# Recommender kernel: the last two tiles back in the loop, and the pair products packed, turned, copied and projected in three chunks

## The chip, the cores and the metric

One core of one Trainium2 chip runs the whole kernel. The metric is device time in microseconds. Before the change three runs gave 515.98, 517.83 and 518.05 us, median 517.83 us.

## The reference

A batch of 2048 rows goes through three dense layers, 26 embedding rows are looked up for each, all pairs of the 27 vectors are multiplied, and the dense output with the 351 pair products is projected to 512 columns:

```python
h = jax.nn.relu(dense @ W0 + b0)          # 13 -> 512
h = jax.nn.relu(h @ W1 + b1)              # 512 -> 256
b_mlp_out = h @ W2 + b2                   # 256 -> 128
emb = jax.vmap(lambda tbl, idx: tbl[idx])(emb_tables, emb_indices)   # 26 tables, 6250 x 128
T = jnp.concatenate([b_mlp_out[:, None, :], sparse], axis=1)         # (2048, 27, 128)
Z = jnp.einsum('bnd,bmd->bnm', T, T)
Z_flat = Z[:, row, col]                   # upper triangle, 351 values
return jnp.concatenate([b_mlp_out, Z_flat], axis=1) @ Wp + bp        # (2048, 512)
```

Everything is float32.

## The kernel before, in words

The batch is cut into 16 tiles of 128 rows. A step handles two tiles, s=0 and s=1, which share one pass of the dense layers; there are 8 steps. The engines run five separate programs that meet only at semaphores, each in the order in which it is written.

- GpSimd (L239 to L258) is one straight line of indirect DMAs. Each fetches one table's rows for one tile: 25 tables for an even tile, 24 for an odd one, whose table 23 SyncE fetches row by row (L226 to L237). Before a tile's gathers it waits until TensorE has transposed the tile two before, whose buffer it reuses (L250).
- The 26th table is not gathered. It stays in SBUF as 50 cuts of 125 rows, and for a step VectorE compares the indices with each cut's row numbers (`hot_set`, five comparisons a set, L499 to L507) and TensorE multiplies the 0/1 matrices with the cuts (`hot_rows`, L274 to L284, one matrix multiply a cut, seen as two instructions). Half of a step's 50 cuts are done ahead, in the step before it, between the other work of its tiles.
- For a tile TensorE transposes 25 gathered blocks in seven groups, k=0 to 6, of four tables and a last one (L324), and VectorE and ScalarE copy them in turns into `vecT`. Then come 128 small products of 27 by 27 into `gram_ps` (L336) and the dense part of the projection (L341).
- The rest of a tile is a chain that goes from engine to engine: VectorE turns `gram_ps` into `prod` (L552); ScalarE appends 13 wrapped rows (L432), packs all 351 pairs in one copy (L439); TensorE turns three blocks of 117 into `pair_ps` (L348); VectorE copies all three (L554); TensorE projects them (L358); ScalarE copies the result (L443) and issues its store (L445).

A function `step(i, more)` writes this for TensorE, ScalarE and VectorE. It stands in a loop over steps 0 to 6 (`more` true) and once more behind the loop for step 7 (`more` false), where the work ahead for a next step is left out.

Of the kernel before, what the change touches and what calls it, by code (L numbers as in the profile page):

```python
# [19 lines left out]
def recommender_kernel(nc, dense, indices, w0, b0, w1, b1, w2, b2, tables, wp, bp, out):  # L20
# [4 lines left out]
    ACT = mybir.ActivationFunctionType  # L25

    P = 128
# [52 lines left out]
    with ctx:  # L80
# [25 lines left out]
        hot_raw = sb("hot_raw", [P, BATCH], i32)  # L106
        hot_row = sb("hot_row", [P, STEPS, SLOTS, P])
        hot_table = sb("hot_table", [CUT, CUTS, D])
        hot = sb("hot", [P, RING * SET, SLOTS * P])
        near_raw = hot[0:1, 0:BATCH // (SLOTS * P), :].rearrange("a r c -> a (r c)").bitcast(i32)  # L110
        dense_sb = sb("dense_sb", [P, TILES, FEATURES])
        denseT = sb("denseT", [FEATURES + 1, TILES * P])
        features = sb("features", [FEATURES + 1, SLOTS * P])
# [147 lines left out]
        def _(pe):  # L261
# [43 lines left out]

            def step(i, more):

                for s in range(SLOTS):
                    for k in range(GROUPS):
                        g = GROUPS * s + k  # L310
                        if s == 0:
                            mlp_block(i, k)
                            if k < SETS - AHEAD:
                                hot_rows(i, (AHEAD + k) * SET, (AHEAD + k + 1) * SET)
                        elif more:
# [24 lines left out]
                    pe.wait_ge(wp_loaded, 16 * (2 + len(WP_LOADS)))  # L340
                    pe.matmul(out_ps[:, :], vecT[s][:, :, 0], wp_mlp[:, :], start=True, stop=False)  # L341
                    if s == 0 and more:
                        hot_rows(i + 1, 0, BESIDE - 1)
                    elif more:
# [5 lines left out]
                    if s == 0 and more:  # L350
                        hot_rows(i + 1, BESIDE - 1, BESIDE)
                    elif more:
                        hot_rows(i + 1, AHEAD * SET - 1, AHEAD * SET)
                    pe.wait_ge(ones_ready, 2)
                    pe.wait_ge(pairs_copied, SLOTS * i + s + 2)
                    for c in range(CHUNKS):
                        k = PAIRS + (c == CHUNKS - 1)
                        mm = pe.matmul(out_ps[:, :], pairT[0:k, c, :], wp_pair[0:k, c, :],  # L358
                                       start=False, stop=(c == CHUNKS - 1))
                    mm.then_inc(projected, 1)  # L360

            with pe.Fori(0, STEPS - 1) as i:
                step(i, True)
            step(STEPS - 1, False)

        @block.scalar
        def _(act):
# [41 lines left out]

            def step(i, more):  # L410
                for s in range(SLOTS):
                    for k in range(GROUPS):
# [3 lines left out]
                        if g % 2:  # L416
# [4 lines left out]
                                           trans_ps[1][:, 0:m, :], ACT.Copy).then_inc(copied_act, 1)  # L421
                        if s == 1 and k == 2 and more:
# [8 lines left out]
                    act.wait_ge(turned, SLOTS * i + s + 2)  # L431
                    act.activation(prod[:, N:N + HALF, N - HALF:N], prod[:, 0:HALF, N - HALF:N], ACT.Copy)\  # L432
                        .then_inc(wrapped, 1)
                    act.wait_ge(wrapped, SLOTS * i + s + 1)

                    first = prod[:, 1, 0:1]
                    src = bass.AP(tensor=first.tensor, offset=first.offset,
                                  ap=[list(first.ap[0]), [Q + 1, N], [Q, HALF]])
                    act.activation(pairs[:, :, :].rearrange("p c (r k) -> p (c r) k", k=HALF), src, ACT.Copy)\  # L439
                        .then_inc(packed, 1)  # L440
                    act.wait_ge(projected, SLOTS * i + s + 1)
# [4 lines left out]
                                  out_sb[s][:, :]).then_inc(stored[s], 16)  # L446

            with act.Fori(0, STEPS - 1) as i:
                step(i, True)
            step(STEPS - 1, False)  # L450
            for s in range(SLOTS):
# [3 lines left out]
        def _(dve):  # L455
# [54 lines left out]
            dve.wait_ge(cut_ready, 1)  # L510
            raw = hot_raw[:, :].rearrange("q (p i s) -> q i s p", i=STEPS, s=SLOTS)
            for k, (a, b) in enumerate(((0, 1), (1, 4), (4, STEPS))):
                part = hot_row[:, a:b, :, :]
                under = scratch[:, 0:(b - a) * SLOTS * P].rearrange("q (i s p) -> q i s p", s=SLOTS, p=P)
                dve.tensor_scalar(part, raw[:, a:b, :, :], last_row, floor, ALU.min, ALU.max).then_inc(hot_step, 1)
                dve.wait_ge(hot_step, 3 * k + 1)
                dve.tensor_scalar(under, part, zero, wrap, ALU.is_lt, ALU.mult).then_inc(hot_step, 1)
                dve.wait_ge(hot_step, 3 * k + 2)
                dve.tensor_tensor(part, part, under, ALU.add).then_inc(hot_step, 1)
                dve.wait_ge(hot_step, 3 * k + 3)  # L520
                if k == 0:
                    for q in range(RING):
                        hot_set(0, q)
# [3 lines left out]
            dve.memset(gram_ps[:, :, :], 0.0).then_inc(gram_zeroed, 1)  # L527
            def step(i, more):
                for s in range(SLOTS):
                    for k in range(GROUPS):  # L530
# [10 lines left out]
                        if s == 0 and k <= 2:  # L541
                            hot_set(i, AHEAD + RING + k)
                        if s == 0 and 3 <= k <= 4 and more:
                            hot_set(i + 1, k - 3)
                        if s == 1 and k in (0, 2, 3) and more:
                            hot_set(i + 1, {0: 2, 2: 3, 3: 4}[k])
                        if s == 1 and k == 5 and more:
                            hot_set(i + 1, AHEAD)
# [9 lines left out]
            with dve.Fori(0, STEPS - 1) as i:  # L558
                step(i, True)
            step(STEPS - 1, False)  # L560


# [25 lines left out]
```

## Time and profile before

| what | value |
|---|---|
| median of three runs | 517.83 us |
| the profiled execution's own time | 517.87 us |
| its span, first to last instruction | 515.8 us |
| TensorE busy | 436.2 us (85%) |
| GpSimd busy | 373.1 us (72%) |
| VectorE busy | 220.6 us (43%) |
| ScalarE busy | 119.8 us (23%) |
| mean granted TensorE clock | 0.946 of full speed |

The granted clock has two levels in this trace: 1.00 is 2.4 GHz, 0.50 is 1.2 GHz; a stretch with a value between holds some of each. Busy time counts an engine's operations only: time that a sequencer spends issuing is not in it. The times of single instructions are of the profiled execution, whose own time is 0.04 us above the median.

### The profile page before, as it was taken

What the parts mean: (1) busy time and instruction counts of PE and PEld (TensorE: products, weight loads), DVE (VectorE), ACT (ScalarE), POOL (GpSimd) and SP (SyncE); (2) the same over time, 40 slices, a digit from 0 to 9 for tenths busy, and PEclk for the clock granted to TensorE, in tenths of its full rate; (3) what the DMA queues carried; (4) which work ended last, traced back from release to release, by engine and by line L of the source; (5) the groups of instructions that cost most, each with busy time, mean ns of one, the idle gap of its engine ahead of it and who ended that gap; (6) DMA issues with size and microseconds to landing.
All of it is one profiled execution on the core that took longest, in us unless ns stands there. A gap on an engine that the chain in (4) does not pass through costs nothing.

```text
span 515.8 us, 15614 instructions
## 1 busy us (share of the span) xinstructions
PE 436.2 (85%) x5728; PEld 320.0 (62%) x5728; DVE 220.6 (43%) x519; ACT 119.8 (23%) x197; POOL 373.1 (72%) x400
## 2 busy tenths in 40 slices
PE   4499795898979989898979889898979886897736
PEld 2378573576756767486756767585757765576333
DVE  7965343263544425263543425453544435251211
ACT  3002221122212322122212322122312322122221
POOL 6777777777777777777777777777777777777730
PEclk9789897999999999899999999999999999999666
DMA  9973343333334343433434343333434333343420
GB/s 239 243 136 53 55 79 52 73 59 52 72 54 73 53 75 54 73 55 53 75 52 77 52 72 56 71 55 57 73 52 75 52 75 52 54 76 55 67 38 22
DMA packets 23330, 36.92 MB, mean 72 GB/s; under 512 B 11824, under 2 KB 13744, under 8 KB 23183
## 3 DMA queue, kind: packets, MB, share of 16 engines
q0 software_dynamic: 12544, 25.72, 33.2%
q1 hardware_dynamic: 5492, 4.84, 4.0%
q10 hardware_dynamic: 5276, 6.13, 3.7%
q8 instruction: 11, 0.18, 0.1%
q14 instruction: 7, 0.06, 0.0%
HBM read 32.45 MB, written 4.19 MB: 71 GB/s over the span
## 4 chain that ended last, share of the span: by engine, by line
PE 38%; POOL 26%; issue 14%; SPq 14%; DVE 3%; ACT 3%; DMA 1%; POOLq 0%; ACTq 0%; DVEq 0%
POOL rows L255 26%; PE hot_ps L281 15%; PE gram_ps L336 7%; SPq L236 6%; PE out_ps L358 6%; PE trans_ps L324 4%; SPq L223 4%; PE mlp_ps L299 3%; PE mlp_ps L296 2%; DVE prod L552 2%; SPq L231 2%; ACT pairs L439 1%; PE pair_ps L348 1%; DVE pairT L554 1%; SPq L216 1%
## 5 line engine op out<-in xcount | busy, mean ns | idle before, releaser
L255 POOL DMA_INDIRECT rows<-in_L_rec_emb_tables_dram,row_idx x392 | 372.2, 950 | 121.5 <-issue 119.0
L281 PE MATMUL hot_ps<-hot,hot_table 125*128 125x256 f32 x800 | 201.8, 391 | 9.0 <-DVE hot L504 9.0
L281 PEld LDWEIGHTS hot_ps<-hot,hot_table 125*128 125x128 f32 x800 | 147.3, 194 | 47.5 <-issue 27.4
L504 DVE TENSOR_SCALAR hot<-hot_row,cut_row 125x256 f32 (+1 forms) x400 | 124.7, 377 | 38.1 <-PE hot_ps L281 35.5
L536 DVE COPY vecT<-trans_ps 128x512 f32<-128x512 f32 (+1 forms) x56 | 59.4, 1061 | 136.1 <-PE trans_ps L324 134.4
L420 ACT ACTIVATE vecT<-trans_ps 128x512 f32<-128x512 f32 (+1 forms) x56 | 60.4, 1079 | 107.1 <-PE trans_ps L324 105.0
L336 PE MATMUL gram_ps<-vecT 128*27 128x27 f32 x4096 | 58.5, 198 | 26.4 <-issue 8.1
L324 PE MATMUL trans_ps<-ident,rows 128*128 128x128 f32 x400 | 63.6, 278 | 15.5 <-DMA rows<-in_L_rec_emb_tables_dram,row_idx 9.4
L336 PEld LDWEIGHTS gram_ps<-vecT 128*27 128x27 f32 x4096 | 48.7, 108 | 40.6 <-issue 23.9
L324 PEld LDWEIGHTS trans_ps<-ident,rows 128*128 128x128 f32 x400 | 51.0, 144 | 28.0 <-issue 11.2
L358 PE MATMUL out_ps<-wp_pair,pairT 117*128 117x512 f32 (+1 forms) x96 | 51.4, 676 | 4.5 <-DVE pairT L554 4.5
L552 DVE STREAM_TRANSPOSE prod<-gram_ps 128x864 f32<-128x864 f32 x16 | 17.3, 1083 | 78.3 <-PE gram_ps L336 78.3
L358 PEld LDWEIGHTS out_ps<-wp_pair,pairT 117*128 117x128 f32 (+1 forms) x96 | 19.0, 212 | 29.1 <-issue 20.5
L299 PE MATMUL mlp_ps<-h,w_sb 128*128 128x256 f32 x128 | 30.3, 379 | 0.0
L401 ACT ACTIVATE h<-mlp_ps 128x256 f32<-128x256 f32 x32 | 12.8, 400 | 68.7 <-PE mlp_ps L296 62.5
L432 ACT ACTIVATE prod<-prod 128x169 f32<-128x169 f32 x16 | 5.5, 345 | 99.6 <-DVE prod L552 99.6
L443 ACT ACTIVATE out_sb<-out_ps 128x512 f32<-128x512 f32 x16 | 9.6, 597 | 74.2 <-PE out_ps L358 74.2
L299 PEld LDWEIGHTS mlp_ps<-h,w_sb 128*128 128x128 f32 x128 | 23.1, 190 | 2.5
L348 PE MATMUL pair_ps<-ident,pairs 128*117 128x128 f32 x48 | 10.1, 323 | 14.8 <-ACT pairs L439 14.8
L296 PE MATMUL mlp_ps<-features,w_sb 14*128 14x256 f32 x64 | 22.2, 426 | 0.0
L341 PE MATMUL out_ps<-wp_mlp,vecT 128*128 128x512 f32 x32 | 22.0, 774 | 0.2
L554 DVE COPY pairT<-pair_ps 117x384 f32<-117x384 f32 x16 | 8.9, 558 | 31.0 <-PE pair_ps L348 31.0
(42 smaller groups left out, 108.3 us busy)
## 6 DMA issues: line engine op xcount, KB each, us to landing
rows<-in_L_rec_emb_tables_dram SPq DMA_DIRECT2D x1024, 0.5 KB
rows<-in_L_rec_emb_tables_dram,row_idx POOLq DMA_INDIRECT x392, 2.5
out_dram<-out_sb ACTq DMA_DIRECT2D x16, 256.0 KB, 2.8
hot_table<-in_L_rec_emb_tables_dram SPq DMA_DIRECT2D x5, 560.0 KB
hot_raw<-in_r_emb_indices_dram ACTq DMA_DIRECT2D x1, 1024.0 KB, 7.0
w_sb<-in_L_rec_W_dram ACTq DMA_DIRECT2D x1, 512.0 KB
wp_pair<-in_L_rec_Wp_dram SPq DMA_DIRECT2D x14, 26.0 KB
hot_table<-in_L_rec_emb_tables_dram SPq DMA_DIRECT2D x5, 65.0 KB
```

The lines of the kernel that those rows point to most:

```text
L236: sp.dma_start(rows[ROW_SLOT][first + p:first + p + 1, BY_ROW, :].bitcast(u8), table_bytes[:, bass.ds(start, ROW_BYTES)]).then_inc(near_ga ...
L255: pool.indirect_dma_start(out=rows[s][:, n, :], out_offset=None, in_=table_rows, in_offset=bass.IndirectOffsetOnAxis(ap=row_idx[:, n, t:t ...
L281: mm = pe.matmul(hot_ps[:, 0:SLOTS * P], hot_table[:, c, :], hot[0:CUT, c % (RING * SET), :], start=(c == 0), stop=(c == CUTS - 1))
L296: mm = pe.matmul(dst, w0_sb[:, c * P:(c + 1) * P], features[:, :], start=True, stop=True)
L299: mm = pe.matmul(dst, w1_sb[:, k, (c - K0) * P:(c - K0 + 1) * P], h0[:, k, :], start=(k == 0), stop=(k == K0 - 1))
L324: mm = pe.transpose(trans_ps[g % 2][:, n % GROUP, :], rows[s][:, n, :], ident[:, :])
L336: mm = pe.matmul(gram_ps[Q * j:Q * j + N, g // 16, (g % 16) * N:(g % 16 + 1) * N], v, v, start=True, stop=True)
L358: mm = pe.matmul(out_ps[:, :], pairT[0:k, c, :], wp_pair[0:k, c, :], start=False, stop=(c == CHUNKS - 1))
L420: act.activation(vecT[s][:, :, 1 + GROUP * k:1 + GROUP * k + m].rearrange("d b n -> d n b"), trans_ps[1][:, 0:m, :], ACT.Copy).then_inc(co ...
L504: made = dve.tensor_scalar(hot[0:CUT, (q % RING) * SET + k, :], hot_row[0:CUT, bass.ds(i, 1), :, :].rearrange("q i s p -> q (i s p)"), cut ...
L536: dve.tensor_copy(vecT[s][:, :, 1 + GROUP * k:1 + GROUP * k + m].rearrange("d b n -> d n b"), trans_ps[0][:, 0:m, :]).then_inc(copied_dve, 1)
L552: dve.transpose(prod[:, 0:N, :], src).then_inc(turned, 1)
```

## The change

Three things are changed.

1. Step 7 is run in the same loop as the others. The work ahead for a step 8 that doesn't exist is therefore done too: 25 cuts on TensorE, 7 sets of comparisons on VectorE, one copy of features on ScalarE. `hot_row` and `denseT` are made longer so that there is something to read, and `hot_row`'s new part is set to zero at the start.
2. ScalarE packs nine rows of `prod` at a time into a chunk of 117 pairs. The first chunk needs no wrapped rows and is packed ahead of them.
3. Each chunk is turned into a PSUM bank of its own (`pair_ps` and the two banks of `gram_ps`), copied by itself, and projected by itself. Each hand-over is a semaphore count of its own.

The diff, cut:

```diff
-        hot_row = sb("hot_row", [P, STEPS, SLOTS, P])
+        hot_row = sb("hot_row", [P, STEPS + 1, SLOTS, P])
...
-        denseT = sb("denseT", [FEATURES + 1, TILES * P])
+        denseT = sb("denseT", [FEATURES + 1, (TILES + SLOTS) * P])
...
-        pair_ps = ps("pair_ps", [P, CHUNKS + 1, P])
+        pair_ps = ps("pair_ps", [P, 512])
+        turn_ps = [pair_ps[:, 0:P], gram_ps[:, 0, 0:P], gram_ps[:, 1, 0:P]]
...
+            with pe.Fori(0, STEPS) as i:
...
-                    pe.wait_ge(packed, SLOTS * i + s + 1)
-                    for c in range(CHUNKS):
-                        mm = pe.transpose(pair_ps[0:PAIRS, c, :], pairs[:, c, :], ident[:, :])
-                    mm.then_inc(pairs_done, 1)
+                    def turn(c):
+                        pe.wait_ge(packed, CHUNKS * (SLOTS * i + s) + c + 1)
+                        pe.transpose(turn_ps[c][0:PAIRS, :], pairs[:, c, :], ident[:, :]).then_inc(pairs_done, 1)
+
+                    def project(c):
+                        pe.wait_ge(pairs_copied, CHUNKS * (SLOTS * i + s) + c + 2)
+                        k = PAIRS + (c == CHUNKS - 1)
+                        return pe.matmul(out_ps[:, :], pairT[0:k, c, :], wp_pair[0:k, c, :],
+                                         start=False, stop=(c == CHUNKS - 1))
+
+                    turn(0)
...
+                    turn(1)
                     pe.wait_ge(ones_ready, 2)
...
+                    project(0)
+                    turn(2)
+                    project(1)
+                    mm = project(2)
                     mm.then_inc(projected, 1)
-
-            with pe.Fori(0, STEPS - 1) as i:
-                step(i, True)
-            step(STEPS - 1, False)
...
+                    def pack(c):
+                        first = prod[:, 1 + ROWS * c, ROWS * c:ROWS * c + 1]
...
+                        act.activation(pairs[:, c, :].rearrange("p (r k) -> p r k", k=HALF), src, ACT.Copy)\
+                            .then_inc(packed, 1)
+
+                    pack(0)
                     act.activation(prod[:, N:N + HALF, N - HALF:N], prod[:, 0:HALF, N - HALF:N], ACT.Copy)\
                         .then_inc(wrapped, 1)
                     act.wait_ge(wrapped, SLOTS * i + s + 1)
...
+                    pack(1)
+                    pack(2)
...
+            dve.memset(hot_row[:, STEPS, :, :], 0.0).then_inc(hot_step, 1)
...
-                    dve.wait_ge(pairs_done, SLOTS * i + s + 1)
-                    dve.tensor_copy(pairT[0:PAIRS, :, :], pair_ps[0:PAIRS, 0:CHUNKS, :]).then_inc(pairs_copied, 1)
-                if more:
-                    hot_set(i + 1, AHEAD + 1)
+                    for c in range(CHUNKS):
+                        dve.wait_ge(pairs_done, CHUNKS * (SLOTS * i + s) + c + 1)
+                        dve.tensor_copy(pairT[0:PAIRS, c, :], turn_ps[c][0:PAIRS, :]).then_inc(pairs_copied, 1)
+                hot_set(i + 1, AHEAD + 1)
```

How the order changes on TensorE, at the end of the program, where the last tile is done. Before, this is the straight-line copy of step 7 behind the loop; L324 are the transposes of the gathered blocks, L336 the small products, L348 the turn of the pairs, L358 their projection:

```order
L324 MATMUL trans_ps<-ident,rows 128x128 x25
L336 MATMUL gram_ps<-vecT 27x27 x128
L341 MATMUL out_ps<-wp_mlp,vecT 128x512
L348 MATMUL pair_ps<-ident,pairs 117x128 x3
L358 MATMUL out_ps<-wp_pair,pairT 128x512 x3
```

Now the last tile is the second half of the loop's body (L325, L337, L350 and L355 are the same operations, L282 the cuts of the table in SBUF):

```order
L282 MATMUL hot_ps<-hot,hot_table 128x256 x2
L325 MATMUL trans_ps<-ident,rows 128x128
L329 REGISTER_ALU
L332 REGISTER_ALU
L337 MATMUL gram_ps<-vecT 27x27 x128
L340 REGISTER_ALU
L342 MATMUL out_ps<-wp_mlp,vecT 128x512
L282 MATMUL hot_ps<-hot,hot_table 128x256
L349 ISA
L350 MATMUL pair_ps<-ident,pairs 117x128
L282 MATMUL hot_ps<-hot,hot_table 128x256
L349 REGISTER_ALU
```

```order
L350 MATMUL gram_ps<-ident,pairs 117x128
L355 MATMUL out_ps<-wp_pair,pairT 128x512
L349 REGISTER_ALU
L350 MATMUL gram_ps<-ident,pairs 117x128
L355 MATMUL out_ps<-wp_pair,pairT 128x512
L353 REGISTER_ALU
L355 MATMUL out_ps<-wp_pair,pairT 128x512
```

Cuts of the table now stand between the transposes of the last tile too, one cut ahead of the first turn and one behind it, and the third turn has moved behind the first projection.

On ScalarE, at the end of a tile (here the loop's second tile) the two copies on `prod` before:

```order
L432 ACTIVATE prod<-prod 128x13x13
L439 ACTIVATE pairs<-prod 128x351
L443 ACTIVATE out_sb<-out_ps 128x512
```

and the four now:

```order
L442 ACTIVATE pairs<-prod 128x117 [waits turned]
L446 ACTIVATE prod<-prod 128x13x13
L442 ACTIVATE pairs<-prod 128x117 [waits wrapped]
L442 ACTIVATE pairs<-prod 128x117
L453 ACTIVATE out_sb<-out_ps 128x512 [waits stored1,projected]
```

The first chunk has moved ahead of the wrapped rows, the other two stand behind them.

## Rows read from the trace of the kernel before

**Rows 1.** The page's part 1: busy time, share of the span, instructions.

```profile
PE 436.2 (85%) x5728; PEld 320.0 (62%) x5728; DVE 220.6 (43%) x519; ACT 119.8 (23%) x197; POOL 373.1 (72%) x400
```

**Rows 2.** One line, L255: duration ns min/median/max; then idle before, us, times.

```profile
L255 POOL DMA_INDIRECT rows<-in_L_rec_emb_tables_dram,row_idx x392: 940/944/1517, 3.7 to 494.3; - x196
...
  issue: 119.0, 390
...
  PE trans_ps L324: 0.3, 1
```

**Rows 3.** Chain of waits, last tile: start us, us, what.

```profile
493.03 3.39 DMA rows<-in_L_rec_emb_tables_dram,row_idx
...
496.46 1.13 PE trans_ps L324 x4
...
499.04 1.90 PE gram_ps L336 x109
500.93 1.66 issue
...
504.19 1.09 DVE prod L552
...
508.27 4.39 PE out_ps L358 x6
...
512.68 0.60 ACT out_sb L443
```

**Rows 4.** Timeline, tile 13: start us, us, engine, line, operation.

```profile
431.81 0.95 POOL L255 DMA_INDIRECT rows<-in_L_rec_emb_tables_dram,row_idx  x1 [0.30 <-issue]
...
435.32 0.65 PE L324 MATMUL trans_ps<-ident,rows 128*128 128x128 f32 x4 [1.98 <-DMA rows<-in_L_rec_emb_tables_dram,row_idx]
...
435.81 1.41 PE L281 MATMUL hot_ps<-hot,hot_table 125*128 125x256 f32 x4
...
442.92 1.08 DVE L552 STREAM_TRANSPOSE prod<-gram_ps 128x864 f32<-128x864 f32 x1 [4.53 <-PE gram_ps L336]
...
446.50 2.85 PE L358 MATMUL out_ps<-wp_pair,pairT 117*128 117x512 f32 x6 [0.22 <-DVE pairT L554]
...
449.38 0.60 ACT L443 ACTIVATE out_sb<-out_ps 128x512 f32<-128x512 f32 x1 [4.17 <-PE out_ps L358]
```

**Rows 5.** Timeline, DVE and ACT, tiles 0 and 5.

```profile
62.69 1.08 DVE L552 STREAM_TRANSPOSE prod<-gram_ps 128x864 f32<-128x864 f32 x1 [6.17 <-PE gram_ps L336]
...
69.32 0.60 ACT L443 ACTIVATE out_sb<-out_ps 128x512 f32<-128x512 f32 x1 [4.33 <-PE out_ps L358]
...
207.41 1.08 DVE L552 STREAM_TRANSPOSE prod<-gram_ps 128x864 f32<-128x864 f32 x1 [4.20 <-PE gram_ps L336]
...
215.57 0.60 ACT L443 ACTIVATE out_sb<-out_ps 128x512 f32<-128x512 f32 x1 [5.87 <-PE out_ps L358]
```

**Rows 6.** Windows: length, PE PEld DVE ACT POOL busy, PEclk, DMA share, GB/s.

```profile
446.40:449.20 2.80, 2.71 (x6) 1.06 (x6) 1.50 (x6) 0.00 (x0) 2.02 (x3) 1.00 0.37 60
506.00:508.00 2.00, 1.12 (x4) 0.68 (x3) 0.43 (x1) 0.49 (x1) 0.00 (x0) 0.50 0.00 0
```

**Rows 7.** Timeline, gram of tile 0 in the loop's first pass.

```profile
60.76 1.85 PE L336 MATMUL gram_ps<-vecT 128*27 128x27 f32 x107 [1.77 <-issue]
```

**Rows 8.** Lines by form: xcount | busy us, mean ns | idle before.

```profile
L281 PE MATMUL hot_ps<-hot,hot_table 125*128 125x256 f32 x800 | 201.8, 391 | 9.0 <-DVE hot L504 9.0
...
L401 ACT ACTIVATE h<-mlp_ps 128x256 f32<-128x256 f32 x32 | 12.8, 400 | 68.7 <-PE mlp_ps L296 62.5 <-ACT out_sb L443 6.2
L439 ACT ACTIVATE pairs<-prod 128x351 f32<-128x351 f32 x16 | 12.7, 797 | 0.5
...
L554 DVE COPY pairT<-pair_ps 117x384 f32<-117x384 f32 x16 | 8.9, 558 | 31.0 <-PE pair_ps L348 31.0
...
L432 ACT ACTIVATE prod<-prod 128x169 f32<-128x169 f32 x16 | 5.5, 345 | 99.6 <-DVE prod L552 99.6
...
L478 DVE MEMSET pairT<- 128x384 f32 x1 | 0.4, 378 | 0.0
```

More of the change, by code:

```diff
@@ L304, in mlp_block @@
                 mm.then_inc(mlp_done, 1)
-            def step(i, more):
+            with pe.Fori(0, STEPS) as i:
                 for s in range(SLOTS):
@@ L314, in step @@
                                 hot_rows(i, (AHEAD + k) * SET, (AHEAD + k + 1) * SET)
-                        elif more:
+                        else:
                             hot_rows(i + 1, BESIDE * (k + 1), min(BESIDE * (k + 2), AHEAD * SET - 2))
@@ L341, in step @@
                     pe.matmul(out_ps[:, :], vecT[s][:, :, 0], wp_mlp[:, :], start=True, stop=False)
-                    if s == 0 and more:
+                    if s == 0:
                         hot_rows(i + 1, 0, BESIDE - 1)
-                    elif more:
+                    else:
                         hot_rows(i + 1, AHEAD * SET - 2, AHEAD * SET - 1)
-                    pe.wait_ge(packed, SLOTS * i + s + 1)
-                    for c in range(CHUNKS):
-                        mm = pe.transpose(pair_ps[0:PAIRS, c, :], pairs[:, c, :], ident[:, :])
-                    mm.then_inc(pairs_done, 1)
-                    if s == 0 and more:
+                    def turn(c):
[7 more added lines that the diff above has]
+                    turn(0)
+                    if s == 0:
                         hot_rows(i + 1, BESIDE - 1, BESIDE)
-                    elif more:
+                    else:
                         hot_rows(i + 1, AHEAD * SET - 1, AHEAD * SET)
+                    turn(1)
                     pe.wait_ge(ones_ready, 2)
[L355 to L359, printed above, removed]
+                    project(0)
+                    turn(2)
+                    project(1)
+                    mm = project(2)
                     mm.then_inc(projected, 1)
-            with pe.Fori(0, STEPS - 1) as i:
-                step(i, True)
-            step(STEPS - 1, False)
         @block.scalar
@@ L408, in mlp_copy @@
                                        bias=b2_sb[:, 0:1]).then_inc(mlp_copied, 1)
-            def step(i, more):
+            with act.Fori(0, STEPS) as i:
                 for s in range(SLOTS):
@@ L421, in step @@
                                            trans_ps[1][:, 0:m, :], ACT.Copy).then_inc(copied_act, 1)
-                        if s == 1 and k == 2 and more:
+                        if s == 1 and k == 2:
                             act.activation(features[:, :], denseT[:, bass.ds((i + 1) * (SLOTS * P), SLOTS * P)],
@@ L431, in step @@
                     act.wait_ge(turned, SLOTS * i + s + 2)
+                    def pack(c):
+                        first = prod[:, 1 + ROWS * c, ROWS * c:ROWS * c + 1]
+                        src = bass.AP(tensor=first.tensor, offset=first.offset,
+                                      ap=[list(first.ap[0]), [Q + 1, ROWS], [Q, HALF]])
+                        act.activation(pairs[:, c, :].rearrange("p (r k) -> p r k", k=HALF), src, ACT.Copy)\
+                            .then_inc(packed, 1)
+                    pack(0)
                     act.activation(prod[:, N:N + HALF, N - HALF:N], prod[:, 0:HALF, N - HALF:N], ACT.Copy)\
@@ L434, in step @@
                     act.wait_ge(wrapped, SLOTS * i + s + 1)
[L436 to L440, printed above, removed]
+                    pack(1)
+                    pack(2)
                     act.wait_ge(projected, SLOTS * i + s + 1)
@@ L446, in step @@
                                   out_sb[s][:, :]).then_inc(stored[s], 16)
-            with act.Fori(0, STEPS - 1) as i:
-                step(i, True)
-            step(STEPS - 1, False)
             for s in range(SLOTS):
@@ L515, in _ @@
                 dve.tensor_scalar(part, raw[:, a:b, :, :], last_row, floor, ALU.min, ALU.max).then_inc(hot_step, 1)
-                dve.wait_ge(hot_step, 3 * k + 1)
+                dve.wait_ge(hot_step, 3 * k + 2)
                 dve.tensor_scalar(under, part, zero, wrap, ALU.is_lt, ALU.mult).then_inc(hot_step, 1)
-                dve.wait_ge(hot_step, 3 * k + 2)
+                dve.wait_ge(hot_step, 3 * k + 3)
                 dve.tensor_tensor(part, part, under, ALU.add).then_inc(hot_step, 1)
-                dve.wait_ge(hot_step, 3 * k + 3)
+                dve.wait_ge(hot_step, 3 * k + 4)
                 if k == 0:
@@ L527, in _ @@
             dve.memset(gram_ps[:, :, :], 0.0).then_inc(gram_zeroed, 1)
-            def step(i, more):
+            with dve.Fori(0, STEPS) as i:
                 for s in range(SLOTS):
@@ L542, in step @@
                             hot_set(i, AHEAD + RING + k)
-                        if s == 0 and 3 <= k <= 4 and more:
+                        if s == 0 and 3 <= k <= 4:
                             hot_set(i + 1, k - 3)
-                        if s == 1 and k in (0, 2, 3) and more:
+                        if s == 1 and k in (0, 2, 3):
                             hot_set(i + 1, {0: 2, 2: 3, 3: 4}[k])
-                        if s == 1 and k == 5 and more:
+                        if s == 1 and k == 5:
                             hot_set(i + 1, AHEAD)
```

3 lines of the change are left out of this document (removed).

## The prediction

> **What bounds the kernel now.** I read the busy shares first. TensorE is busy 85% of the span and GpSimd 72% [rows 1], so a first guess is TensorE. The line of the gathers says otherwise: GpSimd's 392 gathers sit idle before them only for issue, 119.0 us in 390 pieces, and only once, for 0.3 us, for TensorE [rows 2]. A gather of 0.944 us and 0.30 us of issue make 1.25 us a gather; the last starts at 494.3 us. So from 3.7 to 494.3 us GpSimd never stops, and TensorE, though busier, is early: at tile 13 it waits 1.98 us for a gather to land before the sixth group (k=5) of transposes [rows 4]. A saving on any other engine moves nothing there, as long as TensorE keeps up. What is left is the tail. The chain of waits over the last tile shows it: the gather of 493.03 lands at 496.42, and from there the chain goes by TensorE, VectorE and ScalarE to the last copy at 512.68 [rows 3]. The two gathers left run beside this. The store behind the copy is unchanged. The change can only be worth what it does to these last 20 us, and what it costs GpSimd earlier.
>
> **Step 7 in the loop: the price.** Added are 25 cuts, 50 matmul records at 391 ns [rows 8], 19.5 us of TensorE, and 35 comparisons on VectorE. Nearly all lie where tile 13 has the same work in the same places, with TensorE still waiting 1.98 us for its gather behind it [rows 4]. So tile 13 of the old kernel is the model for tile 15 of the new one, shifted by one step. The shift is 493.03 - 431.81 = 61.22 us, from the same gather in both [rows 3, 4]. Two cuts lie on the path: they stand between the transposes of k=5 and of k=6, and in tile 13 are a row of 1.41 us for four instructions [rows 4]. Something stands against them: with nothing before it, TensorE met tile 15 at a lower clock, and took 1.13 us for the four transposes that took 0.65 in tile 13 [rows 3, 4].
>
> From landing to VectorE's turn of `gram_ps` I take the two tiles whole. Tile 15 before: 504.19 - 496.42 = 7.77 us [rows 3]. Tile 13: its gather lands at 431.81 + 3.39 = 435.20, the turn starts at 442.92, 7.72 us [rows 4]. So this half comes out even, -0.05 us: the cuts cost what a gap in the small products gives back. That gap is 1.66 us of "issue" at 500.93 in tile 15 [rows 3]. The loop's very first pass has its like, 1.77 us at 60.76 [rows 7], tile 13 has none: I read it as the price of code run for the first time, which step 7's own copy paid and the loop does not.
>
> **The clock in the tail: the gain.** From the start of VectorE's turn to the start of the last copy tile 15 took 512.68 - 504.19 = 8.49 us [rows 3]; tile 13 took 449.38 - 442.92 = 6.46 us [rows 4]. The two had the same instructions but for two cuts. What differs is the granted clock: 0.50 at 506 to 508, 1.00 in tile 13's projection, six instructions of which take 2.85 us there and 4.39 in tile 15 [rows 3, 4, 6]. Ahead of the low stretch TensorE stood idle for the gathers and in the gap. With the cuts it has work there, as in tile 13. Gain: 8.49 - 6.46 = 2.03 us. How sure is the full clock? Of the 14 tiles in the loop 13 take 6.46 to 6.63 us for this stretch (tile 0: 69.32 - 62.69 = 6.63), and one, tile 5, takes 8.16 [rows 5].
>
> The Trainium skill, TensorE: Matmul & The Clock Gate, Part 1, has the throttled clock as the default that activity releases, and warns that the cold stretch of one kernel varies from run to run. Tile 5 agrees, and that is my second rival.
>
> **The chunks.** In the loop they save TensorE time that GpSimd doesn't give out: nothing. On the last tile they count. A pack of 117 pairs is not in the trace. Below: a third of the pack of 351, 0.797/3 = 0.27 us. Above: no cheaper than the whole, 0.80 us. Between: a line through 345 ns for 169 elements and 400 for 256 has a fixed part of 345 - 169 x 55/87 = 238 ns; then 238 + (797 - 238)/3 = 0.42 us [rows 8]. I take 0.42, since the row nearest in size, 169 elements, is at 0.345. The copy of one chunk by VectorE: at least 0.558/3 = 0.19, at most 0.56; I take 0.28. From the end of VectorE's turn (zero), with 0.03 for a hand-over:
> - pack 0 ends at 0.45, the wrapped rows at 0.83, pack 1 at 1.29, pack 2 at 1.74;
> - TensorE turns chunk 0 at 0.48 to 0.70 and does a cut, a half of 0.97 us, to about 1.19; turn 1 at 1.32 to 1.55;
> - project 0 (2.85/3 = 0.95 [rows 4]) to 2.50, its copy being long done; turn 2 to 2.70; its copy ends at about 3.0;
> - project 1 to 3.65, project 2 to 4.60.
> Tile 13 before: 446.50 + 2.85 - (442.92 + 1.08) = 5.35 us [rows 4]. Gain 0.75 us. From turn 1 on TensorE alone sets the end, so pack 2 and the copies are hidden; if a pack is 0.27 the end is at 4.35, a gain of 1.0; if it is 0.80, turn 1 starts at 2.05 and the end is at 5.3, a gain of about 0.
>
> The Trainium skill, VectorE: DVE Perf Modes, section on the TRN2 errata, speaks against cutting: an operation from SBUF pays a fixed cost each time, 224 cycles at 1.2 GHz on ScalarE, and it advises larger tiles. By its formula three packs are 0.85 us against 0.48 for one. The trace has 0.797 for the one, well above it; by the page's 0.28 a pack the gain of the chunks would be the 1.0 above.
>
> **Small costs.** At the start VectorE fills 256 more columns of `denseT` and of `hot_row`; a fill of 384 is 378 ns [rows 8], so about 0.5 us together, from 0 to 0.8. They stand behind the indices that GpSimd waits for. They delay TensorE, but GpSimd needs tile 0 transposed only after 49 gathers, past 64 us, when tile 0's small products are already done (60.76) [rows 7]. Cost nothing; if that cover were gone, 0.5 us. The last set of comparisons, for step 8, runs on VectorE behind the last copy, beside projection and store: nothing. SyncE's and GpSimd's queues are as before. The register work for the new counts lies between operations of engines that wait: nothing, at most 0.1 us on the last tile.
>
> **Sum.** -0.05 - 2.03 - 0.75 = -2.83 us. The profiled execution: span 515.8, own time 517.87, 2.07 around it, which I leave. 517.87 - 2.83 = 515.04; the median of the runs is 0.04 lower. I say 515.1 us, with 0.1 for the register work.
>
> **Rivals.**
> 1. *TensorE idles less at the end and never loses its clock.* The chunks bring TensorE to its gathers earlier in step 7, so low stretches fall otherwise. If the one before the small products goes, the two cuts run full: the row of 1.41 becomes about 0.97, and so do the transposes, together about 0.7, an estimate. 515.1 - 0.7 = 514.4 us. For: in tile 13 the four cut instructions at 435.81 take 1.41 us where the whole kernel's mean of 391 ns overlaps them to less, so a low stretch falls just there [rows 4, 8]. Against: tile 15 must wait for gathers whatever TensorE does.
> 2. *The clock stays low in the last projection all the same*, as in tile 5: +8.16 - 6.46 = +1.70 [rows 5]. 516.8 us. For: more idle time ahead of k=4 and k=5, as TensorE is earlier by 0.75 us a tile. Against: 13 tiles of 14.
> 3. *The chunks give nothing*: pack at 0.80. 515.8 us. Against: the row of 0.345.
> 4. *Slower: dead work on the path at half clock.* The price of the two cuts between k=5 and k=6 at half clock is about 1.9 us instead of 1.4, transposes and copies the same as in tile 15, small products from 500.35, 1.3 later than 499.04 [rows 3]. If the gap of 1.66 us stays too, because the code isn't kept from pass to pass, VectorE's turn starts 1.5 later than before; the chunks give back 0.5. +1.0: 518.9 us. It decides where the gap stays in the loop's last pass and the clock is low; tile 13, without a gap, speaks against it. To be over 0.5% slower it would have to reach GpSimd as well, by a wait for TensorE.
>
> **How the numbers follow.** A measurement of this kernel tells no less than about 0.5%, 2.6 us, from no change: below 515.24 is faster. Forecast 515.1: chance 0.50, its own range 514.3 to 515.9, of which 0.31 under 515.24 and 0.19 over. Rival 1: 0.13, all faster. Rival 2: 0.21, rival 3: 0.10, both same. Rival 4: 0.06, half same, half slower with a wait of GpSimd on top. Faster 0.31 + 0.13 = 0.44; same 0.19 + 0.21 + 0.10 + 0.03 = 0.53; slower 0.03. The range from 513.9 to 517.3 takes in rival 1, the lower bound of a pack, and rival 2 with half a microsecond around it.
>
> **What would show it.** GpSimd's gathers as before, the last at 494.3 us, its idle time for TensorE under 1 us. In the last tile: no issue gap over 0.3 us in the small products; VectorE's turn within 0.3 us of 504.19; clock 1.00 from there; packs of 0.42; two stretches of TensorE with 4.6 us from the turn's end to the last projection's. Wrong would be: a last gather later than 494.3, the clock at 0.50 in the last projection (rival 2), packs near 0.8 (rival 3), or an issue gap in the loop's last pass (rival 4).

## The result

The changed kernel is faster, and by more than was forecast. In six runs of each it takes 512.68 us (511.91 to 513.71) against 517.79 us (515.98 to 518.92): a ratio of 0.9909 with a 95% interval of 0.9882 to 0.9936. Against the forecast of 515.1 us the gain is 5.1 us instead of 2.7, and 512.68 lies below the stated range.

| what | before | after |
|---|---|---|
| profiled execution's own time | 517.87 us | 512.45 us |
| its span | 515.8 us | 510.6 us |
| TensorE busy | 436.2 us | 439.0 us |
| VectorE busy | 220.6 us | 234.7 us |
| mean granted clock | 0.946 | 0.977 |

TensorE and VectorE work more than before and the kernel ends earlier. The engine of the loop is the same as in [rows 2]. One line of the changed kernel, its gathers: duration in ns min/median/max, first and last start, then the idle time before them in us and times.

```profile
L256 POOL DMA_INDIRECT rows<-in_L_rec_emb_tables_dram,row_idx x392: 940/944/1728, 3.6 to 495.0; - x196
...
  issue: 119.2, 391
```

GpSimd no longer waits for TensorE at all, and it finishes no earlier (495.0 against 494.3). All of the gain lies behind the last gathers. The chain of waits of the changed kernel over its last tile (start us, us, what), to be read beside [rows 3]:

```profile
493.72 3.41 DMA rows<-in_L_rec_emb_tables_dram,row_idx
...
497.35 0.66 PE trans_ps L325 x4
498.00 0.87 PE hot_ps L282 x4
...
499.58 2.33 PE gram_ps L337 x144
...
505.59 1.74 PE out_ps L355 x4
...
507.35 0.60 ACT out_sb L453
```

VectorE's turn ran beside a matmul and so stands not in the chain but in the timeline of the changed kernel (start, duration, engine, line, operation, in brackets the idle time before it):

```profile
501.96 1.08 DVE L559 STREAM_TRANSPOSE prod<-gram_ps 128x864 f32<-128x864 f32 x1 [1.56 <-PE gram_ps L337]
```

Four stretches of the last tile, before [rows 3] and after:

| stretch | before | after | difference | forecast |
|---|---|---|---|---|
| start of the gather waited for to start of the k=5 transposes | 493.03 to 496.46 | 493.72 to 497.35 | the gather starts 0.69 later, the stretch is 0.20 longer | 0 |
| k=5 transposes to small products | 2.58 | 2.23 | -0.35 | with the next, -0.05 |
| small products to VectorE's turn | 5.15 | 2.38 | -2.77 | |
| VectorE's turn to the last copy | 8.49 | 5.39 | -3.10 | -2.78 |

Sum: 0.89 - 0.35 - 2.77 - 3.10 = -5.33 us at the last copy, and -5.2 in the span. So one line of the forecast carries nearly the whole miss: the small products. Their stretch in the model tile, tile 13 of the kernel before, is 442.92 - 438.05 = 4.87 us by this row of its timeline and [rows 4]; in the last tile of the changed kernel it is 2.38.

```profile
438.05 2.58 PE L336 MATMUL gram_ps<-vecT 128*27 128x27 f32 x169 [0.61 <-ACT vecT L420]
```

The granted clock in the changed kernel's tail (length, busy times, then PEclk, DMA share, GB/s), beside 0.50 at 506 to 508 in [rows 6]:

```profile
499.00:502.00 3.00, 2.42 (x257) 2.41 (x257) 1.44 (x7) 0.42 (x1) 0.00 (x0) 1.00 0.00 0
504.00:507.00 3.00, 3.00 (x10) 1.30 (x8) 1.90 (x8) 0.45 (x2) 0.00 (x0) 1.00 0.00 0
```

and in the kernel before:

```profile
499.00:502.00 3.00, 1.90 (x144) 1.80 (x144) 0.00 (x0) 0.00 (x0) 0.00 (x0) 0.50 0.02 5
```

### The profile page after: what moved, and what is told of

Its sections match the earlier page's. It is cut to its first block, busy times and chain, and to the rows that moved or that the text cites. A ratio compares the mean times of both kernels' runs of the same rounds, so it can differ in the third digit from the quotient of the medians.

```text
span 510.6 us, 16008 instructions
## 1 busy us (share of the span) xinstructions
PE 439.0 (86%) x5778; PEld 327.1 (64%) x5778; DVE 234.7 (46%) x587; ACT 123.2 (24%) x230; POOL 374.0 (73%) x400
## 4 chain that ended last, share of the span: by engine, by line
POOL 73%; issue 23%; PE 2%; DMA 1%; POOLq 0%; ACT 0%; DVE 0%; DVEq 0%
POOL rows L256 73%; DMA rows<-in_L_rec_emb_tables_dram,row_idx 1%; PE out_ps L355 1%; PE gram_ps L337 0%; DMA raw_idx<-in_r_emb_indices_dram 0%; PE hot_ps L282 0%; POOLq L80 0%; PE out_ps L342 0%; PE trans_ps L325 0%; ACT out_sb L453 0%; ACT vecT L425 0%; PE pair_ps L350 0%; PE gram_ps L350 0%; DVE row_idx L481 0%; DVE table_plus L477 0%
## 5 line engine op out<-in xcount | busy, mean ns | idle before, releaser
L282 PE MATMUL hot_ps<-hot,hot_table 125*128 125x256 f32 x850 | 216.6, 394 | 9.1 <-DVE hot L510 9.0
L282 PEld LDWEIGHTS hot_ps<-hot,hot_table 125*128 125x128 f32 x850 | 158.0, 196 | 49.0 <-issue 27.1
L510 DVE TENSOR_SCALAR hot<-hot_row,cut_row 125x256 f32 (+1 forms) x435 | 134.3, 374 | 28.0 <-PE hot_ps L282 27.1
L325 PE MATMUL trans_ps<-ident,rows 128*128 128x128 f32 x400 | 64.2, 278 | 23.1 <-DMA rows<-in_L_rec_emb_tables_dram,row_idx 15.4
L337 PE MATMUL gram_ps<-vecT 128*27 128x27 f32 x4096 | 59.5, 194 | 24.0 <-ACT vecT L412 7.6
L325 PEld LDWEIGHTS trans_ps<-ident,rows 128*128 128x128 f32 x400 | 50.2, 142 | 37.8 <-issue 18.4
L337 PEld LDWEIGHTS gram_ps<-vecT 128*27 128x27 f32 x4096 | 48.4, 104 | 38.8 <-issue 21.5
L355 PE MATMUL out_ps<-wp_pair,pairT 117*128 117x512 f32 (+1 forms) x96 | 46.4, 600 | 0.0
L442 ACT ACTIVATE pairs<-prod 128x117 f32<-128x117 f32 x48 | 17.7, 399 | 97.2 <-DVE prod L559 96.7
L355 PEld LDWEIGHTS out_ps<-wp_pair,pairT 117*128 117x128 f32 (+1 forms) x96 | 15.6, 189 | 12.1 <-DVE pairT L562 5.6
L342 PE MATMUL out_ps<-wp_mlp,vecT 128*128 128x512 f32 x32 | 19.0, 674 | 0.3 <-issue 0.3
L562 DVE COPY pairT<-gram_ps 117x128 f32<-117x128 f32 x32 | 9.3, 292 | 17.6 <-PE gram_ps L350 17.6
L297 PEld LDWEIGHTS mlp_ps<-features,w_sb 14*128 14x128 f32 x64 | 9.4, 182 | 10.8 <-issue 10.8
```

The lines of the kernel that those rows point to most:

```text
L282: mm = pe.matmul(hot_ps[:, 0:SLOTS * P], hot_table[:, c, :], hot[0:CUT, c % (RING * SET), :], start=(c == 0), stop=(c == CUTS - 1))
L297: mm = pe.matmul(dst, w0_sb[:, c * P:(c + 1) * P], features[:, :], start=True, stop=True)
L355: return pe.matmul(out_ps[:, :], pairT[0:k, c, :], wp_pair[0:k, c, :], start=False, stop=(c == CHUNKS - 1))
L442: act.activation(pairs[:, c, :].rearrange("p (r k) -> p r k", k=HALF), src, ACT.Copy)\
L510: made = dve.tensor_scalar(hot[0:CUT, (q % RING) * SET + k, :], hot_row[0:CUT, bass.ds(i, 1), :, :].rearrange("q i s p -> q (i s p)"), cut ...
```

## The experiments

### 1. The loop alone, and the chunks alone

First, only step 7 back in the loop:

```diff
-            with pe.Fori(0, STEPS - 1) as i:
+            with pe.Fori(0, STEPS) as i:
                 step(i, True)
-            step(STEPS - 1, False)
```

(the same on ScalarE and VectorE, with the longer `hot_row` and `denseT`; pairs in one piece as before).

> The kernel before with only step 7 put back in the loop (with the work ahead for a step 8), the pairs still packed, turned, copied and projected in one piece. Theory A (what the two traces suggest): in the last tile the issue gap of 1.66 us in the small products goes, the clock is full from there, and since no gather runs beside them the 128 small products take 2.3 to 2.6 us instead of 5.13; VectorE's turn starts about 2.5 us earlier after the landing, the rest takes 6.46 instead of 8.49. Together -4.2 us: about 513.6. Theory B (the prediction's model, tile 13 for tile 15): small products 4.6 us, -2.1: about 515.7.

Measured: 513.2 us against 516.4 of the kernel before on that chip, ratio 0.992 (0.9888 to 0.9951). Chain of waits:

```profile
499.19 2.36 PE gram_ps L336 x144
...
501.57 1.09 DVE prod L551
...
508.02 0.60 ACT out_sb L442
```

The small products take 2.36 us, the stretch from the turn to the last copy 508.02 - 501.57 = 6.45 us. Both are theory A's numbers, and 513.2 is close to its 513.6. Tile 13 as the model (theory B, 515.7, with 4.6 us of small products) falls. By the medians the gain is 3.2 us, by the ratio 4.1: the times of the kernel before lie in two groups (experiment 6), and neither figure is good to better than about 1 us.

Second, only the chunks, with the straight copy of step 7 left as it was:

```diff
+                    turn(0)
...
+                    turn(1)
                     pe.wait_ge(ones_ready, 2)
-                    pe.wait_ge(pairs_copied, SLOTS * i + s + 2)
...
+                    project(0)
+                    turn(2)
+                    project(1)
+                    mm = project(2)
```

> The kernel before with only the three chunks; step 7 keeps its own straight copy without work ahead. Theory A: the last tile keeps gap and low clock, the loop is bound by GpSimd and gives nothing; the chunks are worth 0.5 to 1.1 us there: about 517.0. Theory B (chunks alone bring TensorE to more waiting and lower clock): 517.8 or more. The stretch from VectorE's turn to the last copy: 8.49 before, 7.4 to 8.0 by A.

Measured: 515.65 against 516.4 us, ratio 0.9969 (0.9947 to 0.9992). That is 0.75 us by the medians and 1.6 by the ratio; 0.5 to 1.1 were expected. The profiled execution explains some of it:

```profile
501.42 1.69 issue
...
504.76 1.09 DVE prod L566
...
510.26 0.60 ACT out_sb L457
```

Gap and low clock stay in the small products, as expected. But the clock comes back at about 506, where before it came back after 511, and the stretch is 510.26 - 504.76 = 5.50 us, where 7.4 to 8.0 were expected. Whether the chunks bring the clock back earlier or this execution happened to do so isn't shown by one profile.

### 2. Straight copy with the work ahead in it

The loop takes away the gap and the low clock together. Here the straight copy stays, but gets the 25 cuts, 7 sets and the copy of features:

```diff
-            step(STEPS - 1, False)
+            step(STEPS - 1, True)
```

> The kernel before, step 7 still as a straight copy behind the loop but with the work ahead for a step 8 in it (25 cuts, 7 sets, one copy of features). It separates the gap from the clock. Theory A: the issue gap (about 1.7 us) in the small products of tiles 14 and 15 stays since this code runs for the first time, the clock is full or mostly so, so the rest of the tile takes near 6.5 us: about 515.3 (1.7 above the loop alone). Rival: the gap was only a result of the low clock or of nothing queued, then it is as fast as the loop alone, 513.6. If the gap itself drops the clock again, it stays near 517.

Measured: 516.1 against 516.4 us, ratio 0.9997 (0.9967 to 1.0027). No gain: neither of the two first expectations, 515.3 and 513.6. The chain of the profiled execution, which took 518.51 us and so is one of the longer of the twelve, shows what happened in it:

```profile
500.03 2.53 issue
502.56 1.61 PE gram_ps L336 x104
504.18 1.84 issue
```

TensorE arrives with a full clock (1.00 up to 502 in the windows), as the work ahead was to bring. Then it stands still twice, 2.53 and 1.84 us, where the kernel before stood still once, 1.66 us. The first gap begins at full clock, so the gaps do not come from a low clock. The clock falls to 0.50 before the small products are through, and is back at 1.00 by 510. From VectorE's turn (506.67) to the last copy (513.57) it takes 6.90 us. So the work ahead brought 8.49 - 6.90 = 1.59 of the 2.04 us that the loop gains there, and the gaps took it back: 4.37 us of them instead of 1.66.

Whether a gap by itself takes the clock down these runs don't settle. Here it fell after one of 2.53 us. In the last tile of experiment 3 it stayed at 1.00 through one of 2.50 us.

### 3. Is the gap the price of code that isn't at hand?

In the loop-only kernel TensorE's body is made two steps long. Instructions, data and order stay the same.

```diff
-            with pe.Fori(0, STEPS) as i:
-                step(i, True)
+            with pe.Fori(0, STEPS // 2) as j:
+                step(j * 2, True)
+                step(j * 2 + 1, True)
```

> The loop-only kernel with TensorE's loop body made two steps long (four passes instead of eight); instructions, data and order are the same, every product is computed. Theory A (the gap is the price of code that isn't at hand, and a body of one step stays at hand from pass to pass): if twice the body no longer stays, every tile's small products get a gap of 1.5 to 2.5 us, TensorE comes to 60 us a step or more, and the last tile has the gap and the low clock of before: 517 or more. If a body of two steps still stays, only the first pass has gaps and the time is that of the loop alone, about 513. Rival (the gap belongs to the last iteration or to leaving the loop, not to the code's size): 513 too, with no gap in the middle passes.

Measured: 533.6 us, ratio 1.0305 (1.026 to 1.0349): 16 us slower than the kernel before and 20 above the loop alone. GpSimd's last gather still starts at 494.7, so TensorE has fallen behind it. Gaps come in middle passes too. Timeline, the small products of two tiles:

```profile
276.25 0.54 PE L336 MATMUL gram_ps<-vecT 128*27 128x27 f32 x41 [1.11 <-issue]
...
315.49 1.79 PE L336 MATMUL gram_ps<-vecT 128*27 128x27 f32 x107 [1.64 <-issue]
```

Over the whole line of small products the idle time put down to issue is, in this kernel,

```profile
  issue: 63.0, 84
```

and in the loop-only kernel

```profile
  issue: 25.6, 91
```

This view adds matrix multiplies and weight loads, so a gap can stand in it twice. The waits of the multiplies alone are 25.4 us in 17 pieces against 5.4 us in 14: about one gap a tile. One part of the expectation did not come in: the last tile has the gap but not the low clock.

```profile
518.58 2.50 issue
...
521.68 1.09 DVE prod L552
...
528.14 0.60 ACT out_sb L443
```

The granted clock is 1.00 in every window from 514 to 528, and the turn to the last copy takes 6.46 us, as with no gap at all.

So a body of one step is at hand on its second pass and a body of two steps isn't. It is the size of the body that decides here, and the straight copy paid because nothing had run it before, not because it stood at the end. A step is about 712 matmul records and as many weight loads in the profile, 1424 instructions; two steps are 2848.

The Trainium skill, Advanced Engine Details and Errata, ISA Cache, gives TensorE 128 KB for code, in units of 16 KB or 256 instructions. An estimate from that page: 1424 instructions are 89 KB and fit, 2848 are 178 KB and don't (each record taken as one instruction, the body's few others left out). The runs agree, though they would with any border between the two sizes. They agree with the unit too: in the straight copy with work ahead the timeline's small products fall in groups of 96, 128 and 32 records, each with its weight load, so the gaps stand 256 instructions apart:

```profile
502.56 1.61 PE L336 MATMUL gram_ps<-vecT 128*27 128x27 f32 x128 [2.53 <-issue]
506.02 0.59 PE L336 MATMUL gram_ps<-vecT 128*27 128x27 f32 x32 [1.84 <-issue]
```

### 4. What makes the small products slow in every tile but the last

In the changed kernel 256 instructions take 2.33 us in tile 15 and 4.04 in tile 13, both at a granted clock of 1.00:

```profile
438.28 4.04 PE L337 MATMUL gram_ps<-vecT 128*27 128x27 f32 x256 [0.60 <-ACT vecT L425]
```

In tile 13 gathers run beside them, in tile 15 none. So gathers were put beside tile 15's (they write where nobody reads any more):

```diff
+            pool.wait_ge(transposed, GROUPS * (TILES - 1))
+            for n in range(8):
+                pool.indirect_dma_start(
+                    out=rows[0][:, n, :], out_offset=None, in_=table_rows,
+                    in_offset=bass.IndirectOffsetOnAxis(ap=row_idx[:, n, TILES - 2:TILES - 1], axis=0),
+                ).then_inc(extra, 16)
```

> The changed kernel with eight more gathers of GpSimd behind the last one (into tile 14's buffer, no one reads them), so that gathers run beside the small products of tile 15. Theory A (gathers beside them slow the small products): the 256 instructions take 4.0 us or more as in tile 13 instead of 2.33, with pauses of about 0.2 us every 1.25 us, and the time grows by about 1.7 us. Rival (it is the clock's or the code's state at the loop's end): 2.3 us, and the same time.

Measured once: 514.41 us, span 512.6 against 510.6. Timeline:

```profile
499.54 3.95 PE L345 MATMUL gram_ps<-vecT 128*27 128x27 f32 x256 [0.61 <-ACT vecT L433]
...
501.31 0.30 PEld L345 LDWEIGHTS gram_ps<-vecT 128*27 128x27 f32 x22 [0.18 <-issue]
...
502.55 0.30 PEld L345 LDWEIGHTS gram_ps<-vecT 128*27 128x27 f32 x21 [0.18 <-issue]
```

3.95 instead of 2.33 us: theory A holds. The pauses of the weight loads come back every 1.25 us (501.31, 502.55), the beat of the gathers, and a second series stands between them (500.53, 501.80, 503.03): two pauses a gather. The five pauses make 0.91 us of the 1.62; the rest is in the loads between them, 2.96 us in all against 2.25. VectorE's turn starts 1.90 us later (503.86 against 501.96), and the stretch from the first small product to it is 4.32 us against 2.38.

What in a gather does it? Two more kernels put something else there: fills by GpSimd,

```diff
+            for n in range(8):
...
+                pool.memset(rows[0][:, n % 4 * 6:n % 4 * 6 + 6, :], 0.0).then_inc(extra, 1)
```

> The changed kernel with eight fills of 768 columns by GpSimd behind its last gather (into tile 14's buffer), so that GpSimd is busy in SBUF, without a DMA, beside the small products of tile 15. Theory A1 (it is the gathers' own traffic, their DMAs or the descriptors, that holds TensorE up): 2.3 us for the 256 instructions, as alone. A2 (any work of GpSimd does): 3 us or more.

and plain loads on SyncE's queue:

```diff
+            sp.wait_ge(transposed, GROUPS * TILES - 2)
+            for n in range(24):
+                sp.dma_start(rows[0][:, n, :], table_rows[n * P:(n + 1) * P, :]).then_inc(extra, 16)
```

> The changed kernel with 24 plain loads of 64 KB each by SyncE's queue once tile 15's fifth group is transposed, so that DMA writes into SBUF run beside the small products with GpSimd idle. Theory A3 (DMA traffic into SBUF is what holds TensorE up): 256 instructions in 3 us or more. A4 (it takes GpSimd's indirect gather, not DMA traffic as such): about 2.3 us, provided that the loads do lie beside them.

Measured once each: 513.51 and 513.1 us. With the fills the small products took 2.33 us, but the fills covered only 0.9 us of them. With the loads, the timeline and a window over them:

```profile
500.25 2.33 PE L342 MATMUL gram_ps<-vecT 128*27 128x27 f32 x256 [0.61 <-ACT vecT L430]
```

```profile
500.00:502.60 2.60, 2.35 (x257) 2.34 (x257) 1.07 (x5) 0.10 (x1) 0.00 (x0) 1.00 0.46 131
```

131 GB/s of plain loads, about twice the 63 GB/s that flow in the loop, do not slow them at all. The fills were then made 14, to cover them:

> The changed kernel with 14 fills of 768 columns by GpSimd behind its last gather instead of 8, so that they cover the small products of tile 15 entirely (8 covered 0.9 of 2.3 us). If only the gathers hold TensorE up, the 256 instructions at full clock take 2.3 us again; if any work of GpSimd does, 3 us or more.

Measured once: 514.63 us. Timeline of this kernel:

```profile
499.30 5.65 POOL L265 MEMSET rows<- 128x768 f32 x7
500.12 4.15 DVE L517 TENSOR_SCALAR hot<-hot_row,cut_row 125x256 f32 x5
...
501.10 2.33 PE L344 MATMUL gram_ps<-vecT 128*27 128x27 f32 x256 [0.60 <-ACT vecT L432]
```

2.33 us again. It takes a gather issued by GpSimd; fills by GpSimd don't do it, and plain loads by DMA don't. Whether it is the issuing of a gather on GpSimd or the gather's own DMA traffic, and why it holds TensorE's issue for about 0.2 us at a time, isn't shown. (The fills do slow another engine: VectorE's five comparisons take 4.15 us beside them, and 1.36 in the changed kernel. They end at 504.2 and hold VectorE's turn back by about 0.7 us; the rest of this kernel's longer time is a later last gather, 495.5, and a low clock up to 500.)

### 5. Do loop and chunks add, and what in the chunks counts

The changed kernel again, on two more chips, with the loop-only kernel and a variant on the second.

> The changed kernel itself, beside the others on one chip. Loop and chunks are expected to add: its stretch from VectorE's turn to the last copy was 5.38 us against 6.46 in the loop-only kernel, so it should be 1.07 us under that one, ratio to before 0.990.

Measured: 512.62 us, ratio 0.9907 (0.9881 to 0.9933), the first result once more.

> The loop-only kernel a second time, on the chip of the next two. 3 to 4 us under the kernel before.

> The changed kernel on the same chip as the loop-only one. By the traces 1.07 us faster than it.

Measured, on one chip, six runs each: 513.38 us for the loop alone and 512.76 for the changed kernel, ratios to before 0.9924 and 0.9909. The chunks are worth 0.62 us here by the medians; the traces said 1.06 (5.39 against 6.45), and the spread of either kernel's runs is above 1 us, so the two are not in conflict.

The profiles of these two runs show something else: the low clock can fall into the small products of the last tile in the loop too. The changed kernel's, with its window:

```profile
500.09 3.01 PE L337 MATMUL gram_ps<-vecT 128*27 128x27 f32 x256 [0.60 <-ACT vecT L425]
```

```profile
501.00:502.00 1.00, 1.00 (x107) 1.00 (x100) 0.00 (x0) 0.00 (x0) 0.00 (x0) 0.50 0.00 0
```

They take 3.01 us instead of 2.33, and 2.90 in the loop-only kernel beside it; both own times, 513.60 and 513.88 us, are among the longer of their kernel. No issue gap stands ahead of them. In six profiles of the loop kernels (this one, the changed kernel's other two, the variant below and the loop-only kernel's two) none has the gap in the last tile, and four have full clock in its small products. So the loop takes the gap away each time, the low clock only mostly.

In the variant the first chunk is packed behind the wrapped rows:

```diff
-                    pack(0)
                     act.activation(prod[:, N:N + HALF, N - HALF:N], prod[:, 0:HALF, N - HALF:N], ACT.Copy)\
                         .then_inc(wrapped, 1)
                     act.wait_ge(wrapped, SLOTS * i + s + 1)
+                    pack(0)
                     pack(1)
```

> The changed kernel with the first chunk packed behind the wrapped rows instead of ahead of them. Theory A (on the last tile TensorE starts its unbroken work at turn 1, which waits for pack 1, and pack 1 ends at the same time either way): no more than 0.1 us slower. Rival (the early first chunk is what gives the chunks their gain): 0.35 us slower.

Measured: 512.31 us, ratio 0.9909 (0.9882 to 0.9937): by the times no slower. By the trace my theory A is wrong: from VectorE's turn (501.10) to the last copy (506.86) it takes 5.76 us against 5.39, 0.37 longer, which is the rival's number. The cut behind turn 0 starts later, and turn 1 waits for it. The times don't show 0.37 us because the end of the gathers moves by more than that: the last one started at 494.1 in this profile and at 495.0 in the changed kernel's.

### 6. The kernel before, profiled again

Its times on the first chip of the experiments fall in two groups, 13 of 23 from 515.0 to 516.6 and 9 from 518.1 to 519.6, with one at 517.15 between.

> The kernel before, a second look. Its times fall in two groups, near 515.5 and near 519. If the clock of the last projection sets which, a run near 515.5 shows 1.00 in the last projection and a stretch from VectorE's turn to the last copy near 6.5 us, one near 519 shows 0.50 and 8.5 us or more.

> The same, a third look, to have both groups if chance allows.

Measured: 519.97 and 517.62 us, so neither is of the faster group. The chain of the slower:

```profile
501.57 2.07 issue
...
509.30 5.47 PE out_ps L358 x6
```

and of the faster:

```profile
500.56 1.76 issue
...
508.00 4.42 PE out_ps L358 x6
```

The gap stands in both (2.07 and 1.76 us), as in the first profile. The last projection takes 5.47 us where the clock is at 0.50 throughout and 4.42 where it comes back on the way. That is 1.05 of the 2.35 us between them; 1.0 is the gathers' end, 494.9 against 493.9, and 0.3 the gap. So the clock of the last tile does move this kernel's time from run to run. That it also makes the group near 515.5 is likely (the chunks-only kernel's profiled execution, with the clock back at 506, took 515.22) but not shown.

## Why the prediction was wrong, point by point

- **What bounds the kernel.** Right. GpSimd's gathers set the time up to 495 us in both kernels, and the work that the change moves inside the loop is worth nothing there. The kernel with the two-step body shows the condition "as long as TensorE keeps up": it lost 16 us when TensorE didn't. (One gather was left beside the tail, the one of 494.28, not two; nothing hangs on it.)
- **Step 7 in the loop: the price.** This is the step that failed. It took the stretch from landing to VectorE's turn whole from tile 13, 7.72 us against 7.77, as if the same instructions would take the same time in tile 15. In the changed kernel it took 501.96 - 497.13 = 4.83 us. Of the 2.89 us between 7.72 and 4.83, the small products are 2.49 (4.87 against 2.38). Tile 13's run beside gathers, tile 15's when GpSimd has finished, and gathers put beside tile 15's made them 1.94 us longer (experiment 4). The 0.55 us left stay open. Tile 13's low clock (0.57 from 438 to 440) doesn't explain them: in the changed kernel's tile 13, at full clock, the stretch is 443.11 - 438.28 = 4.83 us. The second part is 0.50 us from the k=5 transposes to the small products (2.73 against 2.23): tile 13 had a low clock where the two cuts stood, 1.41 us for four instructions against 1.03 in the changed kernel's tile 15. Told from tile 15 before, the step reads: gap -1.66; small products at full clock 2.33 instead of 1.90 + 1.52 at half, -1.09; transposes and cuts -0.35; the transposes start 0.18 later behind the landing; together -2.9 us where the forecast had -0.05.
- **The gap as the price of code run for the first time.** Right, and the prediction named it, but then let it vanish inside the comparison with tile 13. Written as a term of its own, with nothing for the cuts, it would have carried the forecast to 515.1 - 1.66 = 513.4.
- **The clock in the tail.** Right in kind and size: 8.49 to 6.45 us in the loop-only kernel, -2.04 against -2.03 forecast. The reason given, work for TensorE ahead of it, brought 1.59 of it by itself in experiment 2, with the gaps still there (8.49 to 6.90). What the gaps do to the clock is open (experiments 2 and 3). Tile 5 was a difference between tiles of one execution; that the low stretch also varies from run to run experiment 6 shows, 5.47 and 4.42 us for the same six instructions.
- **The chunks.** Right in kind, undersized: 1.06 us by the traces against 0.75. A pack takes 399 ns (0.42 was taken), a copy 292 (0.28), but two packs back to back take 0.70 us and a pack and the wrapped rows overlap by 0.1, so turn 1 starts 1.17 us after the turn's end instead of 1.32; and the projections' six instructions and the turn between them end 4.28 after it instead of 4.60.
- **The warning of the Trainium skill against cutting** (VectorE: DVE Perf Modes, the TRN2 errata). The fixed cost is there: three packs are 1.20 us, one was 0.797. The change wins all the same because only the first two packs stand on the path.
- **Small costs.** Covered, as said. The last gather starts 0.69 us later in the profiled pair. Over all 16 profiled executions it starts anywhere from 493.9 to 495.5 us, so scatter is enough to explain it. But the eight with the whole change average 495.0 and the three of the kernel before 494.4, so a cost of up to about 0.6 us on GpSimd isn't excluded.
- **The rivals.** Rival 1 named one thing that happened, cuts and transposes at full clock (0.50 of its 0.7 us, against tile 13), not the larger one. Rivals 2 to 4 did not come in. Experiment 2 comes near rival 4: dead work plus a gap that stays gave no gain at all.
- **Range and chances.** 0.44 stood on faster and 0.53 on the same. The range was built around mechanisms of the model tile, so a wrong model lay outside of it.

## What to carry to other kernels

When one repetition of a tile is used as the model for another, list what ran beside each of them, and take terms that a trace shows by themselves (a gap, a stretch at half clock) as terms of their own instead of letting a comparison of wholes swallow them. A straight copy of a loop body for the last pass costs TensorE stalls of about 2 us each for code it hasn't run; running the body once more, with dead work in it, was cheaper here by 3 us or more. Dead work in the straight copy gave nothing, as the stalls stayed and there were two of them. And a loop body can grow past the size that stays at hand: one step to two cost 20 us.

## What the runs showed of the hardware that was not expected

- Gathers issued by GpSimd slow TensorE's run of small matmuls, with two pauses of about 0.2 us for each gather: 256 instructions take 2.33 us alone, 3.95 beside gathers every 1.25 us, 2.33 beside fills by GpSimd and 2.33 beside 131 GB/s of plain loads.
- TensorE's code stalls of 1.1 to 2.5 us come on every pass for a body of 2848 matmuls and weight loads, and for one of 1424 only when it is first run.
- The granted clock fell to 0.50 after a stall of 2.53 us in one kernel and stayed at 1.00 through one of 2.50 us in another.
- VectorE's five comparisons of 125 x 256 take 4.15 us beside GpSimd's fills and 1.36 alone.
